# Polyphase 32x32-tile convolution on TensorE for all q, k and v blocks

**Profiler page.** How to read it: one execution, slowest core, us unless ns; L and a number is a source line. 1 busy time by engine, 2 the same in 40 slices (tenths; PEclk the granted TensorE clock), 3 DMA queues, 4 the chain that set the end, 5 groups by cost and what they waited for, 6 DMA issues and landing times.

```text
span 609.2 us, 7664 instructions; the slowest of 8 cores (605.8 to 609.2 us)
## 1 busy us (share of the span) xinstructions
PE 571.9 (94%) x3044; PEld 332.9 (55%) x3044; DVE 445.4 (73%) x573; ACT 210.6 (35%) x356; POOL 20.5 (3%) x15
## 2 busy tenths in 40 slices
PE   0799999999999999999999759999999999999997
PEld 0344676666666667875544423454545555555563
DVE  4442677677667767663324949999999999999966
ACT  0310565665555565662204201421322222221000
POOL 0200000520000001000000000000000000000000
PEclk9999999999999999999999879999999999999999
DMA  8930200000000000000002850867067907680003
GB/s 235 281 139 2 103 1 2 34 1 1 1 0 2 1 1 1 0 1 2 0 1 47 201 125 1 186 146 196 15 141 153 220 0 157 137 185 2 1 0 138
DMA packets 14627, 43.56 MB, mean 72 GB/s; under 512 B 4608, under 2 KB 5376, under 8 KB 14208
## 3 DMA queue, kind: packets, MB, share of 16 engines
q1 hardware_dynamic: 13440, 40.98, 27.5%
q10 hardware_dynamic: 1152, 2.10, 0.9%
HBM read 14.42 MB, written 2.10 MB: 27 GB/s over the span
## 4 chain that ended last, share of the span: by engine, by line
PE 71%; DVE 17%; SPq 6%; DMA 3%; issue 2%; ACT 1%; POOL 0%; ACTq 0%; DVEq 0%
PE bank L480 10%; PE bank L501 10%; PE scores L617 9%; PE bank L490 8%; PE bank L529 8%; PE bank L591 7%; DVE side L956 6%; SPq L430 5%; DVE acc L956 5%; PE bank L518 5%; PE bank L471 5%; PE scores L633 4%; PE scores L650 2%; DMA u<-in_x 2%; PE bank L549 1%
## 5 line engine op out<-in xcount | busy, mean ns | idle before, releaser
L891 DVE TENSOR_REDUCE neg_max<-scores 128x1 f32<-128x1024 f32 x64 | 78.2, 1224 | 41.7 <-PE scores L617 40.1
L956 DVE SCALAR_TENSOR_TENSOR acc<-pad,dw_kv_sb,acc 128x1024 f32<-128x1024 f32 x80 | 102.1, 1277 | 6.3 <-ACT acc L659 6.3
L956 DVE SCALAR_TENSOR_TENSOR side<-pad,dw_kv_sb,side 128x1024 f32<-128x1024 f32 x72 | 91.9, 1276 | 0.0
L529 PE MATMUL bank<-x,w_sb 128*128 128x512 f32 x192 | 85.4, 595 | 2.2 <-ACT k_t L659 1.5
L659 ACT ACTIVATE probs<-scores,neg_max 128x1024 f32<-128x1024 f32 x64 | 71.4, 1116 | 38.6 <-DVE neg_max L891 36.8
L617 PE MATMUL scores<-k_st,q_st 128*128 128x512 f32 x256 | 80.1, 435 | 0.6 <-ACT probs L659 0.6
L490 PE MATMUL bank<-ident,probs 128*128 128x128 f32 x512 | 66.3, 272 | 0.5 <-DVE k_st L876 0.5
L490 PEld LDWEIGHTS bank<-ident,probs 128*128 128x128 f32 x512 | 59.3, 141 | 7.6 <-DVE k_st L876 0.7
L480 PE MATMUL bank<-u,wqk_sb 128*128 128x512 f32 x128 | 59.9, 616 | 3.3 <-ACT u L659 3.3
L501 PE MATMUL bank<-pt,vy 128*64 128x256 f32 x512 | 58.8, 382 | 0.6 <-DVE pt L896 0.6
L529 PEld LDWEIGHTS bank<-x,w_sb 128*128 128x128 f32 x192 | 35.4, 190 | 43.7 <-issue 41.6
(11 more groups left out here) (80 smaller groups left out, 502.3 us busy)
## 6 DMA issues: line engine op xcount, KB each, us to landing
kv_shifted<-pad SPq DMA_DIRECT2D x112, 144.0 KB, 3.3
shifted<-qpad SPq DMA_DIRECT2D x64, 153.0 KB, 3.4
w_sb<-in_w SPq DMA_DIRECT2D x4, 768.0 KB, 7.8
u<-in_x SPq DMA_DIRECT2D x4, 512.0 KB, 7.5
wqk_sb<-in_w0qk SPq DMA_DIRECT2D x4, 512.0 KB, 8.2
x<-in_x SPq DMA_DIRECT2D x1, 2048.0 KB, 12.7
wproj_sb<-in_wproj SPq DMA_DIRECT2D x1, 2048.0 KB, 18.5
out<-y ACTq DMA_DIRECT2D x8, 256.0 KB, 2.1
```

The costliest lines, as they stand in the source:

```text
L529: last = mm(b[:], w1_sb[:, k, t, :], x1[:, k, h * HALF:(h + 1) * HALF], start=(k == 0), stop=(k == CB - 1))
L891: v.tensor_reduce(neg_max[:, n % 4:n % 4 + 1], scores[n % 2][:], AX_X, ALU.max, negate=True)\
L956: v.scalar_tensor_tensor(dst, pads[d % 2][:, ty:ty + H, tx:tx + W], dw_kv_sb[:, d, taps[i]:taps[i] + 1], so_far, ALU.mult, ALU.add).then_i ...
```

**Timings so far.**

| | before |
|---|---|
| time, median of 3 runs | 610.57 us (610.08 to 610.86) |
| span of the profiled execution (its own time) | 609.2 us, slowest of 8 cores (605.8 to 609.2) |
| PE busy | 571.9 us, 94%, 3,044 products |
| PE weight loads busy | 332.9 us |
| DVE busy | 445.4 us, 73% |
| ACT busy | 210.6 us |
| POOL busy | 20.5 us |
| 40 to 320 us: PE / DVE busy | 278.1 / 167.9 of 280 us |
| 320 to 609.2 us: PE busy | 271.1 of 289.2 us |
| granted TensorE clock, tenths, in 40 slices | 9 in all but slices 27 and 28 (8 and 7, counted from 1) |

**Computes.**

```python
qkv = _conv(x, w_qkv)                                  # 1x1, 512 -> 1536
agg = _conv(_conv(qkv, w_dw, groups=w_dw.shape[0], pad=2),   # depthwise 5x5
            w_pw, groups=GROUPS_PW)                    # 1x1 in groups of 8 channels
qkv = jnp.concatenate([qkv, agg], axis=1)
qkv = qkv.reshape(B, -1, 3 * DIM, H * W)               # DIM = 8
q = jax.nn.relu(qkv[:, :, :DIM])
k = jax.nn.relu(qkv[:, :, DIM:2 * DIM])
v = qkv[:, :, 2 * DIM:]
v = jnp.pad(v, ((0, 0), (0, 0), (0, 1), (0, 0)), constant_values=1.0)
vk = jnp.einsum('bhdn,bhen->bhde', v, k)
out = jnp.einsum('bhde,bhen->bhdn', vk, q)
out = out[:, :, :-1] / (out[:, :, -1:] + EPS)
return x + _conv(out, w_proj)
```

**Patch.** All twelve blocks (q, k and v of four sets) are now filtered on TensorE; `CONV_BLOCKS` is empty. ScalarE splits each block of `P1` into its four pixel phases (even and odd rows and columns) as it copies it, into `img`. SyncE writes this to DRAM and reads it back as `im`, in which 32 partitions hold 8 channels by 4 phases. A fused weight holds depthwise taps times pointwise weights for 32 inputs (8 channels by 4 phases) and 32 outputs (the same) at 9 offsets. GpSimd makes the twelve fused weights during layer 0, 128x4608 each, and SyncE stores them in DRAM and loads them back in layer 1. `PC` does a block: 9 offsets by 4 column tiles by 4 row tiles of 32x32, each over 256 columns. ScalarE copies the result to `mix`; k and v are then transposed (`TC`) in place of `PW`, and q goes through DRAM to `q_agg`.

```diff
-KV_MOVES = [0, 1, 1, 1, 1, 1, 1, 2]
+IMAGES = [(j, t) for j in range(SETS) for t in (1, 0, 2)]
+CONV_BLOCKS = [(j, t) for j in range(SETS) for t in (1, 2) if (j, t) not in IMAGES]
...
+            for n in range(len(IMAGES)):
+                sp.wait_ge(fused_made, n + 1)
+                sp.dma_start(fused[n], made_w[:, n % 2].rearrange("p f s a c m -> p f (s a c m)")).then_inc(fused_out[n % 2], 16)
+
             sp.wait_ge(product, products(("V", QB - 1)))
             sp.dma_start(w_small[:], w0out).then_inc(wout_in, 16)
             for j in range(2, PAIRS):
                 sp.wait_ge(product, products(("QK", j - 2, 0, 1)))
                 sp.dma_start(wqk_sb[:, j % 2], w0qk[j]).then_inc(wqk_in[j % 2], 16)
...
+                elif step[0] == "IMW":
+                    sp.dma_start(image[n], img[n % 2].rearrange("p f a b -> p (f a b)")).then_inc(image_out[n % 2], 16)
+                elif step[0] == "IMR":
+                    sp.wait_ge(image_out[n % 2], 16 * (n // 2 + 1))
+                    if n >= 2:
+                        sp.wait_ge(pc_done, n - 1)
+                    rows = image[n].rearrange("(c r d) (f i) -> (r d f) c i", r=QUADS, d=DIM, f=PHASES)
+                    sp.dma_start(im[n % 2].rearrange("p c a b -> p c (a b)"), rows).then_inc(im_in[n % 2], 16)
+                elif step[0] == "WC":
+                    rows = fused[OF_IMAGES.index(IMAGES[n])].rearrange("(c r d) f m -> (r d f) c m", r=QUADS, d=DIM)
+                    sp.dma_start(wc[n % 2][:].rearrange("p c s a m -> p c (s a m)"), rows).then_inc(wc_in[n % 2], 16)
+                elif step[0] == "QB":
+                    sp.wait_ge(pc_read, QIMAGES[j] + 1)
+                    for c in range(QUADS):
+                        rows = slice(c * QUAD, (c + 1) * QUAD)
+                        sp.dma_start(mixed[j, rows].rearrange("(r o) f b -> (o f) r b", r=QUADS),
+                                     mix[QIMAGES[j] % 2][rows]).then_inc(mixed_out, 16)
+                    sp.wait_ge(mixed_out, 16 * QUADS * (j + 1))
+                    sp.dma_start(q_agg[j], mixed[j].rearrange("p f b -> p (f b)"))\
+                        .then_inc(q_agg_in[j], 16)
...
-                elif step[0] == "CONVQ":
-                    for m, (my, mx) in enumerate(MOVES):
+                elif step[0] == "PC":
+                    pe.wait_ge(im_in[n % 2], 16 * (n // 2 + 1))
+                    pe.wait_ge(wc_in[n % 2], 16 * (n // 2 + 1))
+                    if n:
+                        pe.wait_ge(pc_read, n)
+                    for m in range(REACH * REACH):
+                        sx, dy = divmod(m, REACH)
                         for c in range(QUADS):
+                            for r in range(QUADS):
+                                rows = slice(r * QUAD, (r + 1) * QUAD)
+                                at = r % 2 * HALF
+                                last = mm(scores[r // 2][c * QUAD:(c + 1) * QUAD, at:at + BLOCKS],
+                                          wc[n % 2][rows, c, sx, dy, :], im[n % 2][rows, c, dy:dy + HB, sx:sx + WB],
+                                          start=(m == 0), stop=(m == REACH * REACH - 1))
+                    last.then_inc(pc_done, 1)
-                elif step[0] == "KVC":
...
@@ gpsimd
-            for j in range(PAIRS):
+            for j in range(2):
+                scale(j)
...
+            for n in range(len(IMAGES)):
+                if n >= 2:
+                    pool.wait_ge(fused_out[n % 2], 16 * (n // 2))
+                v.tensor_tensor(made_w[:, n % 2].rearrange("p f s a c m -> p (f s a) c m"),
+                                pw_im[:, n].unsqueeze(1).unsqueeze(3).broadcast_to((P, steps, DIM, PHASES)),
+                                reach[:, n].rearrange("p f s a m -> p (f s a) m").unsqueeze(2)
+                                .broadcast_to((P, steps, DIM, PHASES)), ALU.mult).then_inc(fused_made, 1)
+
+            for j in range(2, PAIRS):
+                scale(j)
```

More of the change, by code:

```diff
@@ new lines @@
+PHASES = 4
+HB, WB = H // 2, W // 2
+BLOCKS = HB * WB
+HPB, WPB = HP // 2, HP // 2
+PIX = HPB * WPB
+REACH = 3
+GROUP_ROWS = DIM * PHASES
+QIMAGES = [n for n, (j, t) in enumerate(IMAGES) if t == 0]
+CONV_BLOCKS = [(j, t) for j in range(SETS) for t in (1, 2) if (j, t) not in IMAGES]
+SCALAR_TAPS = list(range(2))
+VECTOR_TAPS = list(range(2, TAP_STEPS))
+CONV_STEPS = len(VECTOR_TAPS) + 1
+CHAIN = [(s, j) for j in range(SETS) for s in range(2)]
+SHIFTS = [(0, 0)] * QUADS
+MOVES = [divmod(i, TAPS) for i in range(TAP_STEPS)]
@@ L67 @@
+KV_SHIFTS = [(0, 0)] * QUADS
+KV_PAIRS = [(0, 0)]
+OF_IMAGES = sorted(IMAGES, key=lambda i: (i[1] > 0, i))
+KV_IMAGES = [2 * j + t - 1 for j, t in OF_IMAGES[SETS:]]
+ROUNDS = [[0], [4], [1, 5], [2, 6], [3], [7]]
 PASS = 0.22
 BANKS = 4
-GROUPS = ("V", "QK", "T", "AV", "SPREAD", "OUT", "P1", "TK", "TV", "PW", "VK", "NUM", "TB", "PROJ")
+GROUPS = ("V", "QK", "T", "AV", "SPREAD", "OUT", "P1", "TK", "TV", "PW", "TC", "VK", "NUM", "TB", "PROJ")
 def taps_of_moves():
[L74 to L84, removed]
+    return [[tap] + [None] * (QUADS - 1) for tap in range(TAP_STEPS)]
@@ L149, in add, with conv, used @@
         needs[step], times[step] = [n for n in need if n], time
-    def conv(d):
-        return ("CONV", d, len(VECTOR_TAPS[d])) if d >= 0 else None
+    def conv(e):
+        return ("CONV", e, len(VECTOR_TAPS)) if e >= 0 else None
     whole = 4 * PASS * CB
-    chain = [(s, j) for j in range(SETS) for s in range(2)]
+    aggregated = {}
+    for j in range(SETS):
+        aggregated[j] = []
+        for t in (1, 2):
+            kind = "TC" if (j, t) in IMAGES else "PW"
+            aggregated[j] += [(kind, j, t, h) for h in range(2)]
+    place = {c: n for n, c in enumerate(CHAIN)}
+    def used(kind, s, j):
+        n = place[s, j]
+        earlier = [c for c in CHAIN[:n] if c[0] == s]
+        if not earlier:
+            return []
+        return [("VK",) + earlier[-1]] if kind == "VK" else [("NUM",) + earlier[-1] + (g,) for g in range(3)]
     for j in range(SETS):
@@ L171, in layer1 @@
[L171 to L183, removed]
+            add(rank + 1, ("TK", j, h), PASS, ("P1", j, 1, h), *used("VK", 0, j))
@@ new lines, in layer1 @@
+            add(rank + 1, ("TV", j, h), PASS, ("P1", j, 2, h), *used("VK", 0, j))
+            for t in (1, 2):
+                if (j, t) in IMAGES:
+                    add(10 * place[1, j] - 2, ("TC", j, t, h), PASS, ("PC_READ", IMAGES.index((j, t))), *used("VK", 1, j))
+                else:
+                    e = CONV_BLOCKS.index((j, t))
+                    add(10 * place[1, j] - 2, ("PW", j, t, h), 4 * PASS, conv(e), *used("VK", 1, j))
+    for n, (j, t) in enumerate(IMAGES):
+        read = ("TC",) + IMAGES[n - 2] + (1,) if n >= 2 and IMAGES[n - 2][1] else None
+        add(10 * j + 1, ("PC", n), 4.3, ("IM", n), ("PC_READ", n - 1) if n else None, read)
@@ L184, in layer1 @@
+    for n, (s, j) in enumerate(CHAIN):
+        before = CHAIN[n - 1] if n else None
+        rank = 5 * n
+        made = [(k, j, h) for k in ("TK", "TV") for h in range(2)] if s == 0 else aggregated[j]
         add(rank, ("VK", s, j), 8 * PASS, *made, *([("NUM",) + before + (g,) for g in range(3)] if before else []))
-        q = [("P1", j, 0, h) for h in range(2)] if s == 0 else [("CONVQ", j, h) for h in range(2)]
+        q = [("P1", j, 0, h) for h in range(2)] if s == 0 else [("QA", j)]
         for g in range(3):
@@ L198, in layer1 @@
     done["P1", 0, 1, 1] = 1.0
-    to_copy = list(KV_BLOCKS)
+    to_read, to_tap = list(range(len(IMAGES))), list(range(len(CONV_BLOCKS)))
     ring = [0.0] * BANKS
     pe_free = dve_free = act_free = 0.0
-    waiting, taps = [], [("CONV", d, i) for d in range(2 * SETS) for i in range(len(VECTOR_TAPS[d]) + 1)]
-    never, out = 1e9, []
+    waiting, taps = [], [("CONV", d, i) for d in range(len(CONV_BLOCKS)) for i in range(len(VECTOR_TAPS) + 1)]
+    never, out = 1e9, [("WC", 0), ("WC", 1)]
+    out += [("IMW", n) for n, (j, t) in enumerate(IMAGES) if ("P1", j, t, 1) in early]
     while groups or waiting or taps:
@@ L218, in layer1 @@
             _, d, i = taps[0]
[L219 to L222, removed]
+            ready = max(dve_free, done.get(("TAPS", d), never))
             if ready < at_v:
@@ L247, in layer1 @@
[L247 to L251, removed]
-                if max(made) < never:
-                    out.append(("KV_COPIES", d))
-                    done["KV_COPIES", d] = max(made) + 13.0
-                    to_copy.pop(0)
+                if kind == "PC":
+                    n = chosen[1]
+                    j, t = IMAGES[n]
+                    done[chosen] = pe_free
+                    act_free = max(act_free, pe_free + 0.2) + 1.2
+                    done["PC_READ", n] = act_free + 0.2
+                    if t == 0:
+                        done["QA", j] = act_free + 9.5
+                else:
+                    act_free = max(act_free, pe_free + 0.2) + (1.2 if kind == "P1" else 0.6)
```

(171 more changed lines are left out.)

205 lines of the change are left out of this document (74 added, 131 removed).

**Outcome.** Change in run time: +0.75%.

The changed kernel took 615.44 us (median of 7 runs) beside 610.57 us for the kernel before in the same runs. The ratio is 1.0075, with a 95% interval of 1.0053 to 1.0097: 0.75% slower, or 4.6 us by the ratio. Ratios in this document leave out executions in which the cores of a die ran at a lower clock (up to 657 us here), while medians are over all executions, so a ratio can differ a little from that of the medians.

What follows compares the result with a forecast made beforehand. The prediction took TensorE and VectorE both to bound the second layer before the change and TensorE alone afterwards. Second-layer gain and first-layer stall summed as 610.6 - 19 + 21 = 613 us, range 588 to 645 us.

Steps and rivals of the forecast that it cites:

- The bound: Second layer: TensorE, busy 271 of 289 us, and VectorE both bound it before the change; TensorE alone afterwards.
- The first-layer stall of 21 us: First layer: TensorE stands still about 21 us at unit 16, near 125 us, for query-key weights ready at 146 us.
- The second-layer gain of 19 us: From 320 us on: the stretch takes 270 us instead of 289 us, 19 us less.
- The work term: TensorE's work in the second layer: 271 - 75 - 7 + 66 = 255 us, with the filter at about 66 us.
- The idle term: TensorE's idle time in the second layer: 15 us, longer than the round trips through memory need at best.
- The pace of a tile: Filter block on TensorE: 4.1 us if sixteen tiles stream together, 10 us with serial weight loads; 5 to 6 us expected.
- blocks of 4.1 us with a stall of 10 us: Faster case: sixteen tiles truly stream in the filter and GpSimd ends earlier in the first layer; 593 us in all.
- serial weight loads with the stall of 21 us: Slower case: the filter's weight loads issue one after another, 121 us for all blocks; 650 us in all.

**Why the prediction was right in its total and wrong in its two terms.**

**The outcome and its main cause.** The change took all convolution off VectorE and made the kernel 0.75% slower, 615.4 against 610.6 us. VectorE was not what bound the second layer. With about 128 us of VectorE's convolution time cut out of the kernel before, its order of steps kept, the time fell by only 0.22% (1.3 us). What counts is TensorE. The four-tile convolutions had kept it busy for 75.2 us, and the sixteen-tile filter that replaces them keeps it busy for 78.8 us and adds 18.0 us of pauses inside its own blocks, in which it waited for nothing that the profile shows. With the transfers beside the filter cut to 128 bytes a row from the third block on, those pauses shrank to 7.2 us, TensorE's busy time in the second layer fell from 267.7 to 260.9 us with the clock back at 1.00, and the kernel took 600.0 us, 1.85% less than the kernel before. So the pauses that bulk transfers lengthen, with the low clock that goes with them, are what turns a gain into a loss.

**The bound: right afterwards, wrong before.** The prediction said that TensorE alone would bound the second layer afterwards. VectorE is busy for 63.0 of 292.9 us there, TensorE for 267.7. It also said that both engines bound this layer before the change; the run with VectorE's steps shortened, 1.3 us faster, shows that VectorE did not. No term of the sum was priced by that.

**The first-layer stall of 21 us: wrong, it did not happen.** The prediction had GpSimd make twelve fused weights of 4,608 elements at 8.0 us each and delay the third query-key weights until 146 us. But 4,608 is the number of bytes in a partition, and the description of the change, with its 128x4608, has it as elements too. A fused weight has 36 x 8 x 4 = 1,152 elements of 4 bytes, and GpSimd's rows show 2.17 us for one:

```profile
L878 POOL TENSOR_TENSOR made_w<-pw_im,reach 128x1152 f32<-128x1152 f32 x12 | 25.8, 2168 | 10.3 <-DMA fused<-made_w 10.2
```

All twelve took 25.8 us, with 10.2 us of waiting for their stores. The load of the third query-key weights went out at 74.0 us instead of 63.0, and GpSimd had scaled them by 82.8 us, well ahead of the 125 us at which the prediction put their use:

```profile
L468 SPq DMA_DIRECT2D wqk_sb<-in_w0qk x2: 328/608/887, 74.0 to 109.4; - x2
```

TensorE was busy for 278.1 of 280 us between 40 and 320 us, as before.

**The second-layer gain of 19 us: wrong in sign, a loss of 3.7 us.** The prediction had 255 us of TensorE work and 15 us of idle time; measured were 267.7 and 25.2. The work term was mis-sized mainly in the filter: 66 us expected, 78.8 measured. With the transfers cut and the clock at 1.00 it is 75.1 us, 6.3 us a block where 5.5 had been assumed: that is 9 us of the miss, and the low clock is the other 3.7. The idle term missed the cause entirely. It allowed for round trips through memory; on its slowest core the changed kernel has no wait of the filter for its image or weights. Its 18.0 us are pauses; all those over 0.7 us are pauses that end 1.2 to 1.5 us after a 16 KB packet of instructions has landed.

**How the instructions come in.** A block has 288 weight loads and 288 products. Halving the columns of each product cut the filter's busy time from 78.8 to 54.1 us but raised its pauses from 18.0 to 34.1 us and left the kernel at 616.2 us. With the bulk transfers cut as well it took 594.4 us (one execution), yet 20.6 us of pauses stayed, among them one of 1.05 us in a block beside which the core's DMA engines moved nothing but two instruction packets. In the changed kernel itself the pause from 448.57 to 450.09 us has no data packet beside it either. So there are two parts: a limited pace of instructions that holds even when nothing else moves on the core, and bulk transfers that lengthen the pauses. The run with small transfers shows that they do; that they do it by holding the instruction packets up is argued from the timing, as no run changed the instruction path itself.

**The pace of a tile.** The prediction bounded a block between 4.1 us (sixteen tiles stream together) and 10 us (one weight load of 35 ns after another). The block lies between, nearer the first. With small transfers the filter is busy for 75.1 us over 256 columns and 52.2 us over 128; an estimate from these two is that 45.8 us of the 75.1 go with the columns and 29.3 us do not. The median distance of two product starts in a block is 16 ns, with a weight load for each product. The Trainium skill, in "TensorE: Matmul & The Clock Gate", "Measured speedup vs the span model", gives about 4 ns a tile for packed matmuls; this trace, where each tile also loads its weights, shows four times that. The same page, under "LDWEIGHTS (loading the stationary operand)", gives columns / 1.2 in ns, 27 ns for 32 columns as an estimate; with a pair every 16 to 17 ns the loads must overlap here, and the trace shows it: 3,456 load records of 104 ns each fill only 51.8 us.

**The total.** 613 us was forecast and 615.4 measured because the two misses, 21 us too much and 23 us too little, cancelled. That is luck, and the direction came out right for a reason that does not exist. The prediction's two other cases don't add up by its own terms either: blocks of 4.1 us with a stall of 10 us give 610.6 - 36 + 10 = 585 us and not 593, and serial weight loads with the stall of 21 us give 668 us and not 650.

**What to carry to other kernels.**

Before moving work off a busy engine, find what an emptied engine would be worth: keep the order of the steps and shorten its instructions (shortening its chains here changed the order and cost 20 us). A busy share of 9 tenths can be worth next to nothing. Count the instructions of a many-tile matmul, not only its columns: at 576 instructions in some 6 us the supply of instructions sets the pace, and it gets worse beside bulk loads, so fewer, larger products and transfers placed elsewhere are what to try; neither was tried here. When costing an instruction from its access pattern, write down elements and bytes separately and compare with a row whose shape is printed.

**What the runs showed of the hardware.**

- TensorE stood still for up to 4.1 us in one piece with no wait that the profile shows, each pause over 0.7 us on the slowest core ending 1.2 to 1.5 us after a 16,384-byte instruction packet landed. A pause of 1.05 us came with no other packet on the core's DMA engines.
- Such a pause can cost twice: during the one at 341 us the granted clock fell from 1.00 to 0.50 and stayed there for the rest of the block, and the filter's spacing of product records rose from 21 ns (191 in 4.01 us) to 36 ns (97 in 3.45 us). After the pause of 1.5 us at 449 us it stayed at 1.00.
- GpSimd multiplied 1,152 elements a partition in 2.17 us and 4,096 in 7.1 us, both with two broadcast operands.
